# Beta applied when the Gram tiles are copied, the second dots issued behind the turning, and a few matmuls issued twice

**Trace summary.** How to read it: one execution, slowest core, us unless ns; L and a number is a source line. 1 busy time by engine, 2 the same in 40 slices (tenths; PEclk the granted TensorE clock), 3 DMA queues, 4 the chain that set the end, 5 groups by cost and what they waited for, 6 DMA issues and landing times.

```text
span 725.0 us, 12016 instructions; the slowest of 8 cores (720.4 to 725.0 us)
## 1 busy us (share of the span) xinstructions
PE 599.8 (83%) x3724; PEld 410.8 (57%) x3724; DVE 494.2 (68%) x1388; ACT 321.6 (44%) x818; POOL 361.9 (50%) x913
## 2 busy tenths in 40 slices
PE   8997668888888888888888868797677898889997
PEld 6343357677777766877777742464553345564333
DVE  6999277888888998888888975437596045482112
ACT  3775233554455555545555515316524651451211
POOL 9557375787777788877777740140070600200000
PEclk9999677999999999999999979977667687799999
DMA  3224000000000000000000005052000000633510
GB/s 105 66 73 167 0 1 1 2 1 1 2 1 1 2 1 1 2 1 2 2 1 2 1 0 203 14 183 74 1 0 1 12 2 1 210 122 125 205 58 8
DMA packets 12672, 30.04 MB, mean 41 GB/s; under 512 B 2576, under 2 KB 9360, under 8 KB 10304
## 3 DMA queue, kind: packets, MB, share of 16 engines
q1 hardware_dynamic: 12608, 29.26, 12.3%
HBM read 29.13 MB, written 0.13 MB: 40 GB/s over the span
## 4 chain that ended last, share of the span: by engine, by line
PE 47%; DVE 17%; POOL 15%; issue 10%; ACT 9%; DMA 0%; POOLq 0%; ACTq 0%; SPq 0%; DVEq 0%
PE PS L1125 6%; PE PS L1212 4%; PE PS L1600 4%; PE PS L1222 4%; PE PS L1183 3%; PE PS L1488 3%; POOL scratch L477 2%; DVE PS L1737 2%; PE PS L1344 2%; PE PS L1579 2%; ACT scratch L840 2%; DVE scratch L1986 2%; PE PS L1533 2%; POOL scratch L649 2%; POOL scratch L650 2%
## 5 line engine op out<-in xcount | busy, mean ns | idle before, releaser
L1161 PE MATMUL PS<-scratch 128*128 128x128 f32 x512 | 68.1, 283 | 4.3 <-POOL scratch L619 3.1
L1183 PE MATMUL PS<-scratch 128*128 128x72 f32 x252 | 43.4, 295 | 30.4 <-ACT scratch L840 30.4
L1161 PEld LDWEIGHTS PS<-scratch 128*128 128x128 f32 x512 | 64.7, 199 | 6.3 <-issue 3.5
L1725 DVE TENSOR_TENSOR scratch<-PS,scratch 128x512 f32<-128x512 f32 x64 | 43.8, 684 | 27.2 <-issue 17.2
L1183 PEld LDWEIGHTS PS<-scratch 128*128 128x128 f32 x252 | 34.1, 196 | 45.7 <-ACT scratch L840 45.7
L1125 PE MATMUL PS<-xT,scratch 128*128 128x512 f32 x128 | 59.2, 610 | 0.1
L1737 DVE TENSOR_TENSOR PS<-scratch,PS 128x96 f32<-128x96 f32 (+1 forms) x192 | 52.4, 273 | 6.6
L1709 DVE SCALAR_TENSOR_TENSOR scratch<-PS,cw,scratch 128x511 f32<-128x511 f32 (+2 forms) x72 | 49.1, 744 | 9.7 <-ACT scratch L801 9.7
L840 ACT ACTIVATE scratch<-PS 128x256 f32<-128x256 f32 x63 | 24.4, 388 | 61.2 <-PE PS L1194 61.2
L1194 PE MATMUL PS<-ident,scratch 128*128 128x128 f32 x126 | 25.7, 287 | 26.7 <-DVE scratch L1790 26.7
L1737 DVE TENSOR_TENSOR scratch<-scratch,PS 128x256 f32<-128x256 f32 (+1 forms) x128 | 44.3, 346 | 0.0
(11 more groups left out here) (290 smaller groups left out, 1622.9 us busy)
## 6 DMA issues: line engine op xcount, KB each, us to landing
scratch<-w_gate_up SPq DMA_DIRECT2D x10, 1024.0 KB, 9.8
scratch<-w_qkva SPq DMA_DIRECT2D x32, 128.0 KB, 2.0
kept<-w_gate_up SPq DMA_DIRECT2D x4, 1024.0 KB, 6.2
scratch<-w_down SPq DMA_DIRECT2D x10, 128.0 KB, 7.9
kept<-w_o SPq DMA_DIRECT2D x1, 1024.0 KB, 9.5
kept<-slots SPq DMA_DIRECT2D x1, 1024.0 KB, 5.1
KQ<-w_gate_up SPq DMA_DIRECT2D x1, 1024.0 KB, 5.7
VO<-w_gate_up SPq DMA_DIRECT2D x1, 1024.0 KB, 5.6
```

The lines of the kernel that those rows point to most:

```text
L1161: ins = nc.tensor.matmul(PS[:, DOT_FIRST[m % 2], :].rearrange("p (a t s) -> p a t s", t=C, s=HALF)[:, :, :, s], pick[:, s, :], own_block[: ...
L1183: ins = nc.tensor.matmul(eff[:, :, HG * g:HG * (g + 1)], WT[:, o % 2, g], GM[:, o % 2, g, :, :, c0:c0 + C + 1], start=True, stop=True)
L1725: nc.vector.tensor_tensor(out=N[m % 3][:, :, :, 0:2 * QUAD], in0=PS[:, DOT_FIRST[m % 2], :].rearrange("p (y n c) -> p y n c", y=2, n=NP), ...
```

**Old kernel.**

| | before |
|---|---|
| time, median of 3 | 723.55 us (721.13 to 723.83) |
| the profiled execution's own time | 726.79 us |
| its span on the slowest core | 725.0 us |
| mean granted clock of its 8 cores | 0.905 to 0.918 |
| PE / PEld / DVE / ACT / POOL busy | 599.8 / 410.8 / 494.2 / 321.6 / 361.9 us |
| convolution taps, L1709, x72 | 49.1 us, 744 ns each |
| beta spread copied on ScalarE, L795, x8 in the front | 8.8 us, 1103 ns each |
| first dots L1161, x512 | 68.1 us, 283 ns each |
| second dots L1171, x256 | 38.5 us, 296 ns each |
| effects L1183, x252 | 43.4 us, idle before 30.4 us |
| granted clock of core 1 by stretch: 40 to 60, 60 to 80, 80 to 100, 100 to 120, 120 to 140, 140 to 180 us | 1.00, 0.76, 0.81, 0.79, 0.79, 1.00 |

**Computes.**

```python
x = x + _L0_attn_ref(_layernorm(x), ...)
# in _L0_attn_ref, H = 8 heads, 512 tokens:
q = silu(dconv(x @ Wq)); k = silu(dconv(x @ Wk)) * DK ** (-0.5); v = silu(dconv(x @ Wv))
a = sigmoid(x @ Wa + ba)
beta = sigmoid(x @ Wb + bb)            # one number per token and head
def step(S, ins):
    qt, kt, vt, at, bt = ins
    err = einsum('bhvk,bhk->bhv', S, kt) - vt
    Sn = at[..., None] * S - bt[..., None, None] * err[..., None] * kt[:, :, None, :]
    ot = einsum('bhvk,bhk->bhv', Sn, qt)
    return (Sn, ot)
```

**Patch.** Beta is no longer spread and multiplied into the keys. ScalarE copies the bare keys to the interleaved tile, and beta, gathered into columns by three small matmuls with a masked sum on VectorE behind each, is the per-partition scale of the copies of the own Grams, the later Grams and the turned keys. The first Grams are issued at other places of the front. In the recurrence, TensorE issues the second dots behind the turning of the errors instead of ahead of the first dots; VectorE waits for them only at its second multiplication; ScalarE copies the turned errors ahead of the ends of the decays; and in the fourth block of each chunk two of the first dots' four matmuls are issued twice.

```diff
-SPREADS = {5: 0, 6: 1, 7: 2, 9: 3, 11: 4, 13: 5, 15: 6, 17: 7}
+ROWS_AFTER = {2: 0, 7: 1, 14: 2}
+COLUMNS_AFTER = {2: 0, 8: 1, 14: 2}
...
-                nc.scalar.activation(betaT[:, 0], PS[0:BROWS, BETA_BANK, :], ACT.Sigmoid,
+                nc.scalar.activation(betaT, PS[0:H, BETA_BANK, :], ACT.Sigmoid,
...
-            def spread_kept(n):
-                act.wait_ge(beta_spread, n + 1)
-                nc.scalar.activation(KB[:, n // HG, :, n % HG], PS[:, BETA_BANK, :], ACT.Copy).then_inc(beta_spread_kept, 1)
+            def interleave_keys(n):
+                act.wait_ge(silu_ready, 2 * n + 1)
+                nc.scalar.activation(KI[:, n // HG, :, n % HG], KQ[:, 0, n, 0:L], ACT.Copy).then_inc(keys_interleaved, 1)
...
-                nc.scalar.activation(raw[:, p % 2], PS[:, EARLY_GRAMS if p < 2 else GRAM_BANK, 0:2 * HG * 2 * C],
-                                     ACT.Copy).then_inc(own_gram_kept, 1)
+                nc.scalar.activation(raw[:, p % 2], PS[:, EARLY_GRAMS + p if p < 2 else GRAM_BANK, 0:2 * HG * 2 * C],
+                                     ACT.Copy, scale=beta_cols[:, GN * NCH + p:GN * NCH + p + 1]).then_inc(own_gram_kept, 1)
...
-                    ins = nc.scalar.activation(GM[:, o % 2, g, :, h, 0:n], grams[:, :, h], ACT.Copy, scale=own_h[:, h:h + 1])
+                    ins = nc.scalar.activation(GM[:, o % 2, g, :, h, 0:n], grams[:, :, h], ACT.Copy,
+                                               scale=own_beta[:, (o * GN + g) * HG + h:(o * GN + g) * HG + h + 1])
...
-                    ins = nc.scalar.activation(KBT[:, n], PS[:, GRAM_BANK, n // HG * P:(n // HG + 1) * P], ACT.Copy,
-                                               scale=own_h[:, n % HG:n % HG + 1])
+                    ins = nc.scalar.activation(KIT[:, n], PS[:, GRAM_BANK, n // HG * P:(n // HG + 1) * P], ACT.Copy,
+                                               scale=own_beta[:, o * NP + n:o * NP + n + 1])
...
-                if u == 21:
-                    own_gram(0)
-                if u == 22:
-                    own_gram(1)
+                if 4 <= u < 4 + 2 * H and u % 2 == 0:
+                    interleave_keys(u // 2 - 2)
...
+                errors_turned(m)
                 if i == 2 and o + 1 < NCH:
                     decay_ends(o + 1)
-                errors_turned(m)
...
-            def spread_beta(n):
-                pe.wait_ge(beta_ready, 1)
-                wait(pe, beta_spread_kept, n)
-                nc.tensor.matmul(PS[:, BETA_BANK, :], one_head[:, n, :], beta_parts[:, :], start=True,
-                                 stop=True).then_inc(beta_spread, 1)
+            def beta_rows(j):
+
+                pe.wait_ge(beta_sigmoid_ready, 1)
+                wait(pe, beta_terms_ready, j)
+                pe.wait_ge(constants_ready, 11)
+                nc.tensor.matmul(PS[:, BETA_BANK, :], head_rows[:, j], betaT, start=True,
+                                 stop=True).then_inc(beta_rows_ready, 1)
...
-                wait(pe, own_gram_kept, p)
+                wait(pe, own_gram_kept, p if p >= 2 else 0)
+                if p == 1:
+                    pe.wait_ge(beta_terms_ready, 3)
...
-            def dots_first(m):
+            def dots_first(m, again=0):
 
                 wait(pe, own_gram_masked, m // 2 + 1)
                 wait(pe, decayed_dots_ready, m - 1)
                 own_block = GS[:, m // 2 % 2].rearrange("p y (n b) t -> p y n b t", b=2)
-                for s in range(HALF):
+                for s in (*range(again), *range(HALF)):
...
                 if u == 20:
+                    pe.wait_ge(keys_interleaved, H)
                     pe.wait_ge(decay_ready, H)
-                    pe.wait_ge(beta_keys_ready, H)
                     pe.wait_ge(silu_ready, 2 * H)
                     own_gram(0)
-                if u == 21:
                     own_gram(1)
+                if u == 23:
                     pe.wait_ge(pickers_ready, C // 2)
                     pe.wait_ge(conv_ready, 19)
                     dots_first(0)
                     pe.wait_ge(conv_ready, 20)
                     dots_second(0)
-                if u == 22:
                     later_gram(0, 0, 2)
-                if u == 23:
                     later_gram(0, 1, 2)
                     pe.wait_ge(conv_ready, 23)
...
-                    spread_beta(SPREADS[u])
                 wait(pe, conv_ready, u - 5)
                 project(at_, u % 6, qkv_projected)
                 if u == BETA_AFTER:
                     project_beta()
+                if u in ROWS_AFTER:
+                    beta_rows(ROWS_AFTER[u])
...
-                if i % 2 == 0 and m + 2 < NBLK:
-                    dots_second(m // 2 + 1)
                 if i > 0 and m + 2 < NBLK:
                     for later in ((3,), (4, 5), (6,))[i - 1]:
                         if NB * o + later < NBLK:
-                            dots_first(NB * o + later)
+                            dots_first(NB * o + later, 2 if later == 6 else 0)
                 if i == 1 and o + 1 < NCH:
                     later_gram(o + 1, 1, m // 2 + 3)
                 if m + 1 < NBLK:
                     errors_turned(m)
+
+                if i % 2 == 0 and m + 2 < NBLK:
+                    dots_second(m // 2 + 1)
...
-                dve.wait_ge(second_dots_ready, m // 2 + 1)
                 dve.wait_ge(decays_ready, m // NB + 1)
                 D = DEC[:, u, :, i].unsqueeze(1)
                 nc.vector.tensor_tensor(out=N[m % 3][:, :, :, 0:2 * QUAD],
                                         in0=PS[:, DOT_FIRST[m % 2], :].rearrange("p (y n c) -> p y n c", y=2, n=NP),
                                         in1=D[:, :, :, 0:2 * QUAD].to_broadcast([P, 2, NP, 2 * QUAD]), op=ALU.mult)
+                dve.wait_ge(second_dots_ready, m // 2 + 1)
...
-            def split_beta():
-
-                dve.wait_ge(beta_sigmoid_ready, 1)
-                row, second, third = betaT[:, 0], slice(32, 64), slice(64, BROWS)
-                me.link(nc.vector.tensor_copy(beta_parts[:, :], row))
-                me.link(nc.vector.tensor_tensor(out=row, in0=row, in1=beta_parts[:, :], op=ALU.subtract))
-                me.link(nc.vector.tensor_copy(beta_parts[second, :], betaT[second, 0]))
-                me.link(nc.vector.tensor_copy(beta_parts[third, :], betaT[third, 0]))
-                me.link(nc.vector.tensor_tensor(out=betaT[third, 0], in0=betaT[third, 0], in1=beta_parts[third, :], op=ALU.subtract))
-                nc.vector.tensor_copy(beta_parts[third, :], betaT[third, 0]).then_inc(beta_ready, 1)
-
-            def beta_keys(h):
-                dve.wait_ge(beta_spread_kept, h + 1)
-                dve.wait_ge(silu_ready, 2 * h + 1)
-                part = KB[:, h // HG, :, h % HG]
-                nc.vector.tensor_tensor(out=part, in0=part, in1=KQ[:, 0, h, 0:L], op=ALU.mult).then_inc(beta_keys_ready, 1)
+            def beta_columns(j):
+
+                n = CH if j < GN else 2 * C
+                own_token = by_token if j < GN else own_16
+                dve.wait_ge(beta_rows_ready, j + 1)
+                nc.vector.tensor_tensor(out=beta_terms.rearrange("p (o s) -> p o s", s=n),
+                                        in0=PS[:, BETA_BANK, :].rearrange("p (o s) -> p o s", s=n),
+                                        in1=own_token.unsqueeze(1).to_broadcast([P, L // n, n]), op=ALU.mult).then_inc(beta_terms_ready, 1)
+                dve.wait_ge(beta_terms_ready, j + 1)
+                at_ = j * NCH
+                me.link(nc.vector.tensor_reduce(beta_cols[:, at_:at_ + L // n], beta_terms.rearrange("p (o s) -> p o s", s=n),
+                                                AX_X, ALU.add))
+                if j == GN:
+                    nc.vector.tensor_tensor(out=own_beta[:, :].rearrange("p (o g h) -> p o g h", g=GN, h=HG),
+                                            in0=beta_cols[:, 0:GN * NCH].rearrange("p (g o) -> p o g", g=GN).unsqueeze(3)
+                                            .to_broadcast([P, NCH, GN, HG]),
+                                            in1=own_h[:, :].unsqueeze(1).unsqueeze(1).to_broadcast([P, NCH, GN, HG]),
+                                            op=ALU.mult).then_inc(beta_columns_ready, 1)
 
             for u0 in range(0, 3 * H - 2, 2):
                 convolve(u0)
-                if u0 == 0:
-                    split_beta()
                 if u0 <= C - 2:
                     spread_pickers(u0)
-                if 4 <= u0 < 4 + 2 * H:
-                    beta_keys(u0 // 2 - 2)
+                if u0 in COLUMNS_AFTER:
+                    beta_columns(COLUMNS_AFTER[u0])
```

More of the change, by code:

```diff
@@ L127, in decoder_layer @@
         lngb = sb("lngb", [P, 2])
-        bb_sb = sb("bb_sb", [BROWS, 1])
+        bb_sb = sb("bb_sb", [H, 1])
+        beta_cols = sb("beta_cols", [P, 2 * GN * NCH])
+        own_beta = sb("own_beta", [P, NCH * GN * HG])
         cw = sb("cw", [P, H, 16])
@@ L195, in decoder_layer @@
```

(57 more changed lines are left out.)

21 lines of the change are left out of this document (9 added, 12 removed).

**Estimate beforehand.** VectorE and TensorE were taken as nearly full until 66 us, with TensorE's projections then setting the front's pace. The sum was 723.5 - 12 (front) - 1 (clock) - 2.5 (recurrence) = 708 us, range 699 to 716.

**Outcome.** The kernel now needs 2.4% less time.

The kernel after took 704.52 us (median of 4 runs, 703.49 to 705.83), the kernel before 722.34 us beside it (720.29 to 723.83). The ratio is 0.9756, with a 95% interval of 0.9722 to 0.9791: 17.8 us less. The profiled execution of after took 705.19 us, and its slowest core spans 703.4 us.

The account below looks back on a forecast made before the run.

Parts of the forecast that it names:

- the recurrence's: Recurrence: net gain of 0.2 us for each of 15 chunks, near 2.5 us in the sum.
- The front: Up to the first solve: waits for beta keys and projection go, first solve from 98.47 to about 86 us, 12 us gained.
- A clock that falls less: After the front's gain: a clock falling less may give 1 to 2 us more; the sum takes 1 us.
- The first block of a chunk: Recurrence: errors turn late behind 1.1 us of second dots; putting those behind the turning should give 0.4 us.
- The third block: Recurrence: turning held up hardly 0.3 us, second dots of 1.16 us now stand before the effects; 0.2 us lost.
- the net of a chunk: Recurrence: 0.2 us gained for each of 15 chunks, put at near 2.5 us.
- the repeats: Recurrence: repeated matmuls, some 0.5 us, fit into 1.17 us of idle and bring nothing beyond keeping the already full clock.
- the forecast's strongest rival: Recurrence: new order lets the clock fall, costing 30 us over 300 us, kernel 738 us; slower by over 0.5%: chance 0.03.

**Why the prediction was right on the whole, and where it was not.**

The main cause of the 17.8 us is the change itself: the first solve comes 10 us sooner, and the recurrence takes 5 us less. The numbers that show it: on cores with a mean granted clock of 0.93 or more, the kernel before spans 709.7 us and the kernel after 690.8 us; with the front's change alone it is 699.0 us, with the recurrence's alone 699.8 us. Of these 18.9 us, 10 stand in the front and 4.8 in the recurrence; the last 4 stand behind it, in unchanged code, by subtraction, as none of these cores after was profiled; there, less time at half clock goes with a shorter stage (below). The forecast was 708 us (699 to 716), measured were 704.5 us.

That the number was hit is in part luck. On another chip the same kernel took 721.24 us in the median (708.25 to 744.43 us, 5 executions), outside the forecast's range, against 728.2 us for the kernel before, as some cores were held at 0.81 of full clock for long (their granted clock over the whole span was as low as 0.82). And of the forecast's terms the front's was 2 us too large and the recurrence's 2 us too small, while a gain of some us behind the recurrence was in no term. Point by point:

**The front: 12 us forecast, right in the mechanism and a little too large.** The forecast said that TensorE's wait of 5.2 us for the last beta keys and ScalarE's wait of 5.5 us behind it would go, and that the first solve would come at 86 us. Both waits went. On cores not held at 0.81 in the front, the first solve moved from 99.4 us (18 cores) to 89.0 us with the front's change alone (10 cores) and 89.5 us with all of it (10 cores): 10 us. The term was 2 us too large, and the 2 us were lost ahead of the first decayed dots: on a core not held, these came at 79.0 us (77 forecast), the last taps ended at 84 us (82) and the first solve came at 88.1 us (86). In the profiled execution of after it came at 91 to 93.7 us, as all cores were held at 0.81 for 25 to 45 us of the front; a projection's matmul then took 653 ns in the mean, not 610. That clock was in no term of the sum.

**A clock that falls less: 1 us forecast on top of the 12.** Not borne out as a gain of its own behind the front: the stretch from the first solve to the last effects is 330.2 us with the front's change alone and 329.6 us without it, in the median. Ahead of the first solve the clock does fall less: TensorE was at half clock (1.2 of 2.4 GHz) for 17 to 21 us there before, and for 3 to 10 us after, on the cores not held at 0.81. What that gave is inside the 10 us; no run separates it.

**The first block of a chunk: 0.4 us forecast, 0.58 us measured.** The mechanism was right: the turning no longer stands behind 1.1 us of second dots. It starts 0.94 us sooner behind the write. The second dots, 1.06 us long, then fit almost fully into the time in which ScalarE copies the turned errors: the copy ends at 266.93 us and the effects start at 266.98 us. As the time from the turning to the effects became 0.37 us longer, 0.57 us are left. The term was 0.2 us too small.

**The third block: a loss of 0.2 us forecast, none measured.** This step was wrong in its size. The forecast was that second dots of 1.16 us ahead of the effects would cost more than the turning's late start of 0.3 us gives back. They did put off the effects, by 0.28 us counted from the turning (1.17 us instead of 0.89 us), but the turning starts 0.24 us sooner behind the write: the two cancel, and the block went from 4.94 to 4.92 us. The second dots took 1.06 us at their new place and began while the turning was still running (276.09 us, its end at 276.26 us). What the new place of ScalarE's copy has in this, no run separates. So the net of a chunk was 0.6 us and not 0.2 us: 8.3 us in 14 chunks, where the forecast had 2.5 us in 15 (its own 0.2 us times 15 would be 3 us).

**"The granted clock is already full there, so the repeats bring nothing beyond keeping it."** Half right. Without the repeats, cores with a mean clock of 0.93 or more span 692.0 us, and with them, on another chip, 690.8 us, within the spread of either. Whether the repeats keep the clock from 0.81 stays open: without them, four of eight profiled cores had 115 to 126 us of it inside the recurrence, which then took 335 to 338 us, and no other profiled core of any kernel had it there. And full clock isn't kept: the new order has half-clock stretches of 3.4 us in five of 14 chunks in the median (5.5 without the repeats), where the old order has them in two. Each costs 1.4 us, so some 4 us of the 8.3 us go back. From the first solve to the last effects, 329.6 us became 324.8 us (18 cores each). This is the forecast's strongest rival, that the clock falls inside the recurrence by the new order and costs 30 us: it was real and cost 4 us.

**The rest of the program: nothing forecast.** Its code is unchanged. In the two profiles it is 11.8 us shorter on core 1, with a clock of 0.91 instead of 0.84. That this is a matter of the execution is shown from both sides: the unchanged kernel before took 278.1 us for it on one core at 0.92 and 291.0 us on another at 0.85, and the unchanged kernel after took 289.1 us at 0.88 on another chip. With 100 to 127 us at 0.81 in it, it takes 292.0 us before (14 cores) and 289.2 us after (8 cores). These 3 us go at least in part with half clock: before had 37 to 53 us of it there, after 30 to 44 us. The fit is loose where 0.81 stands too: of two cores after with 43 to 44 us, the stage took 292.7 us on one and 289.8 us on the other. It is close without any 0.81, over three kernels: 30 us at half clock go with 273.8 us, 43 us with 278.1 us. This last stage also has the larger part of what the recurrence's change alone gives beyond its 4.8 us in the recurrence (its two profiled cores without 0.81 took 273.9 us there, the four of the kernel before 277.9 us). Why unchanged code gets fewer half-clock stretches stays open; in one execution with the front's change alone, one core had 30 us of them and the next 43 us.

**Where 0.81 stood in the profiled pair.** After was held at 0.81 mostly in the front, before behind the recurrence. In the front, 45 us at 0.81 cost about 4 us (93.3 against 89.5 us), and behind the recurrence 27 us of it cost some more; before, about 115 us at 0.81 cost 14 us (292.0 against 277.9 us). So in that pair, 21.6 us apart, the clock favoured after by some us. The clocks of the kernel before in the timed runs of the result aren't known beyond its profiled one, so how much of the 17.8 us comes from this isn't shown; that they agree with the 17.3 and 18.9 us at equal clock may be chance in part.

What stays open is how the change affects that clock. On one chip, the kernel with the front's change alone was at 735.0 us by the slowest core, 6.6 us above the kernel before, while its cores at 0.93 or more were 10.7 us faster; with the recurrence's change alone it was at 729.1 us, equal to the kernel before (728.4 us). Cores with a mean clock below 0.90 were 24 of 72 with the front's change alone, 20 of 48 with the recurrence's alone, 18 of 32 with both but without the repeats, and 6 of 72 for the kernel before on that chip; on another one they were 12 of 40 for the whole change and 6 of 104 before. So the change seems to bring more time at 0.81 on these two chips, and by the slowest core that can cost what it gains; by what, no run here isolates, and in the four timed runs of the result it didn't show.

**What to carry to other kernels.**

Take a stage's difference between two profiles as the change's own only after the granted clock of that stage has been compared; cores of the same program at another clock in the same execution are the control here (278.1 and 291.0 us for the same stage). A metric by the slowest core also takes in how often any core is held, so repeat it on another chip. In an engine's program order, work that nobody waits for at once belongs behind the instruction that the chain waits for, where it fills the time of the answer. What is won in a loop can come with more half-clock stretches, as here (five long chunks where two were): count the loop's long rounds, not only its plain ones.

**What the runs showed of the hardware.**

- The records have a third granted clock beside 1.0 and 0.5, 0.8125. It cost 14 us in the 277.9 us of the last stage where it stood for about 115 us of it, and 22 us where it stood for about 240 us (300.3 us). It mostly came and went on pairs of neighbouring cores together. The Trainium skill, "TensorE: Matmul & The Clock Gate", Part 1, names it as a peak-current limiter at 13/16 of the clock that takes a whole die once three of its cores run dense matmuls. The level agrees, 13/16 being 0.8125. The extent doesn't, and the threshold can't be confirmed: cores 4 and 5 had 115 to 125 us of it in the last stage of the kernel before while cores 6 and 7 of the same die were free of it until 619 us, and with two cores launched both had 100 to 121 us of it in the profiles of the kernels before and after. Whether something else ran on that die, the runs don't show.
- A half-clock stretch recurs with a distance of 61.4 us through most of the recurrence of the kernel after, every third chunk of 20.03, 20.02 and 21.49 us. In the kernel before, with chunks of 20.62 us, it stands one to three times in the 14 chunks.
- A chunk that lay wholly at 0.81 took 21.7 us, against 20.02 us at full clock, and 23.0 us where a half-clock stretch fell into it as well. At full clock VectorE is the busiest engine of the recurrence without the repeats (35.53 of 40.00 us, TensorE 34.27); at 0.81 TensorE is (36.79 of 40.90 us, VectorE 33.45).
